# Products of zeros in five waits of TensorE between the channel attention and the transformer

## The edit

Four new groups of products of zeros, of 2, 3, 1 and 1, are issued ahead of the waits for the row transposes, the column transposes, the convolution and the channel transposes. Ahead of the first turning of the tokens there are 11 instead of 5. That is 13 products more, and nothing else differs.

```diff
-WARM = 8, 2, 5, 4, 3, 5, 2, 1
+WARM = 8, 2, 5, 4, 3, 11, 2, 1
+FILL = 2, 3, 1, 1
...
         def tensor(pe):
+            keep_warm(nc, m, 5, FILL[0])
             for b in range(U):
                 pe.wait_ge(m.s_xpw[b], 1)
...
                 nc.tensor.transpose(ps[0:QW, x // 4, P * (x % 4):P * (x % 4 + 1)], pixels[:, x, :], m.ident).then_inc(s_row, 1)
+            keep_warm(nc, m, 5, FILL[1])
             pe.wait_ge(s_rowk, 4)
...
                 ins.then_inc(s_col, 1)
+            keep_warm(nc, m, 5, FILL[2])
             pe.wait_ge(m.s_win, 16 * CG)
...
                 ins.then_inc(s_cv, 1)
+            keep_warm(nc, m, 3, FILL[3])
             pe.wait_ge(s_cvk, REG)
```

## The computation

```python
def _L1_conv_ref(x, pw_w, ...):
    y = einsum('bchw,oc->bohw', x, pw_w)
    x_pw = bn(y, ...) + x
    out = bn(dwconv(x_pw, dwk_w), ...)                 # depthwise 13 x 13
    out = out + bn(x_pw * dw1_w.reshape(1, -1, 1, 1), ...)
    return gelu(out, approximate=False)
# then tokens (N = 256 an image, C = 96): layernorm, attention of 6 heads, layernorm, 4 experts, twice
```

## Baseline

| what | us |
|---|---|
| median of 3 runs | 149.97 (148.38 to 151.41) |
| profiled execution, its own time | 150.6 |
| its span on the slowest core (6) | 148.8 |
| spans of the eight cores | 144.3 to 148.8 |
| TensorE busy with matmuls | 133.8 (90%) |

### One profiled run, no edit

One profiled execution on the slowest core, in us unless ns is written; L12 is line 12 of the kernel. 1 busy time (PEld: TensorE's weight loads), 2 busy tenths in 40 slices (PEclk: granted clock), 3 DMA queues, 4 the chain that ended last, 5 costly groups with the idle time before them and its releaser, 6 DMA issues.

```text
span 148.8 us, 3451 instructions; the slowest of 8 cores (144.3 to 148.8 us)
## 1 busy us (share of the span) xinstructions
PE 133.8 (90%) x1400; PEld 99.2 (67%) x1400; DVE 94.5 (63%) x279; ACT 73.3 (49%) x154; POOL 45.5 (31%) x71
## 2 busy tenths in 40 slices
PE   6859997977858599999999999999899899999992
PEld 2314453657755297656559999996564657999991
DVE  6439994447474749995455758648888426776522
ACT  3031256456614174656777426484493656552630
POOL 8692003055000500000024577812000020487650
PEclk9999999997799959999999999999999999999998
DMA  5899999700000000000000000000000000000100
GB/s 131 192 260 258 200 187 242 200 13 2 4 4 4 4 2 0 0 0 4 0 0 4 0 0 2 7 0 0 0 0 0 4 0 4 0 0 0 31 0 26
DMA packets 2403, 6.65 MB, mean 45 GB/s; under 512 B 1074, under 2 KB 1298, under 8 KB 2260
## 3 DMA queue, kind: packets, MB, share of 16 engines
q1 hardware_dynamic: 2276, 6.32, 18.3%
q10 hardware_dynamic: 112, 0.12, 0.3%
HBM read 6.24 MB, written 0.20 MB: 43 GB/s over the span
## 4 chain that ended last, share of the span: by engine, by line
PE 62%; DVE 19%; DMA 6%; ACT 4%; issue 4%; POOL 2%; SPq 1%; DVEq 0%; POOLq 0%; ACTq 0%
PE ps L1054 13%; PE ps L1044 12%; DMA fold<-in_fold 6%; DVE ca_qk L507 5%; PE ps L637 5%; DVE tr_max L1358 4%; PE ps L905 4%; PE ps L198 3%; PE ps L990 2%; PE ps L970 2%; PE ps L974 2%; DVE tr_stack L1350 2%; ACT tr_high L1203 2%; PE ps L937 2%; PE ps L887 1%
## 5 line engine op out<-in xcount | busy, mean ns | idle before, releaser
L1251 ACT ACTIVATE tr_hidden<-ps,in 128x256 f32<-128x256 f32 x48 | 19.1, 475 | 18.0 <-PE ps L1044 18.0
L1054 PE MATMUL ps<-in,tr_hidden 128*128 128x96 f32 x192 | 23.2, 273 | 0.0
L1054 PEld LDWEIGHTS ps<-in,tr_hidden 128*128 128x128 f32 x192 | 22.5, 192 | 0.0
L845 POOL TENSOR_SCALAR tr_var<-tr_mv 128x2 f32<-128x2 f32 x8 | 1.9, 234 | 65.4 <-DVE tr_mv L1323 65.4
L198 PE MATMUL ps<-zeros 128*128 128x512 bf16 x63 | 18.8, 412 | 1.2 <-DVE zeros L448 1.2
L1225 ACT ACTIVATE tr_pT<-ps 128x1024 f32<-128x1024 f32 (+2 forms) x12 | 10.9, 917 | 7.9 <-PE ps L974 7.9
L1044 PE MATMUL ps<-tr_x_high,w_high 96*128 96x256 f32 x48 | 14.6, 305 | 0.0
L1044 PE MATMUL ps<-tr_x_low,w_high 96*128 96x256 f32 x48 | 13.8, 287 | 0.0
L1358 DVE TENSOR_REDUCE tr_max<-ps 128x4 f32<-128x1024 f32 (+2 forms) x12 | 12.7, 1083 | 1.4 <-PE ps L941 1.3
L1044 PE MATMUL ps<-tr_x_high,w_low 96*128 96x256 f32 x48 | 13.5, 281 | 0.0
L1452 DVE SCALAR_TENSOR_TENSOR tok<-ps,tr_gates,tok 128x96 f32<-128x96 f32 x32 | 8.7, 309 | 5.1 <-PE ps L1054 4.3
(11 more groups left out here) (194 smaller groups left out, 266.5 us busy)
## 6 DMA issues: line engine op xcount, KB each, us to landing
in<-in_in SPq DMA_DIRECT2D x2, 774.0 KB, 15.5
windows<-in_windows SPq DMA_DIRECT2D x8, 168.0 KB, 11.3
w<-in_w SPq DMA_DIRECT2D x2, 576.0 KB, 13.6
in<-in_in SPq DMA_DIRECT2D x2, 327.8 KB
fold<-in_fold SPq DMA_DIRECT2D x1, 648.0 KB, 8.8
const<-in_const SPq DMA_DIRECT2D x1, 257.0 KB, 9.3
x<-in_x SPq DMA_DIRECT2D x1, 192.0 KB, 3.2
out<-tok SPq DMA_DIRECT2D x2, 96.0 KB, 1.9
```

The source lines that it names most:

```text
L1054: ins = nc.tensor.matmul(ps[:, RES[e % 2], C * t:C * (t + 1)], hid[:, e % 2, c, P * t:P * (t + 1)], m.layers[l].w2[:, HC * e + c, :], star ...
L1251: nc.scalar.activation(hid[:, e % 2, c, :], hidden_slot(step), ACT.Gelu, bias=m.layers[l].b1[:, step:step + 1]).then_inc(s_h[u], 1)
```

## Forecast, written ahead of the run

The prediction took a serial TensorE chain of transposes, evictions and convolution as the bound, with waits ending at VectorE's or ScalarE's last eviction. From 149.97 us it took 1.5 of a possible 2.0: 148.5 us, range 147.0 to 150.3.

## Measured

Faster: a run takes 0.7% less time than it did.

| | before | after |
|---|---|---|
| median, us | 149.25 (20 runs, 148.38 to 160.84) | 148.12 (20 runs, 147.32 to 149.66) |
| ratio to before | | 0.993, 95% interval 0.9907 to 0.9954 |
| profiled execution, its own time | 150.6 | 148.64 |
| its span, slowest core | 148.8 (core 6) | 146.8 (core 7) |

A forecast was written before the change was run, and what follows sets the result against it.

The forecast's parts named there:

- The sum: Whole kernel: 149.97 us less 1.5 us, from half to all of a 2.0 us gain, is 148.5 us.
- The products can bring time only by keeping the clock: TensorE around the change: products of zeros gain only by keeping its clock at 2.4 GHz, at most 2.0 us.
- 1.3 us lost in the convolution at the lower clock: Convolution, core 6: first 221 matmuls took 22.2 ns each against 16.5 at full clock, 1.3 us lost.
- the "issue" wait: Inside the convolution: a 0.65 us wait put down to "issue", which the new products leave unfilled.
- About 1 us lost behind the turning: First score products, behind 1.60 us idle ahead of the first token turning: clock 0.59, an estimated 1 us lost.
- 2.0 us is the bound, and half to all of it comes: Slowest core's span: core 6's 148.8 against core 4's 146.8 us bounds the gain; half to all expected.
- All end before their wait does, nothing is added: New products in TensorE's waits: three 0.64 us in 0.88, six 1.28 us in 1.60; nothing added at full clock.
- The other side: Clock already half at issue: six products take 2.6 us in 1.60, others overrun, 1.3 us more; no separate chance given.

## Looking back

### Why the prediction was right in its time, and where its steps missed

The main cause of the outcome: the four small groups of products ahead of the waits of the convolution block, with the shift of the instruction stream that they bring, all but end the falls of TensorE's clock from 2.4 to 1.2 GHz in the convolution and behind the first turning of the tokens. In the kernel before 203 of 320 cores had a mean clock under 0.993 (40 executions), such a core took 0.9 to 1.0 us longer than the others of its executions (146.2 against 145.3, 146.1 against 145.0), and the slowest core, which is the time, was one of them in 38 of 40. With the change it was 3 of 152 in the first measurement and 2 of 96 in a second, and 1 of 88 with the four groups alone. The time fell from 149.25 to 148.12 us (ratio 0.993, 0.9907 to 0.9954). In the profiled executions the gain of the mean core lies behind the first turning: 3.79 us to the second turning before, 3.14 after, and 0.13 us less from there to the end, while from the first convolution matmul to the first turning it took 14.23 us before and 14.49 after.

The number came out in part by luck. The sum started from 149.97 us, the median of three runs, where 20 runs gave 149.25; and it took off 1.5 us, where 1.05 came. The two errors go opposite ways, and 148.5 stands 0.4 us above the 148.12 measured.

- "The products can bring time only by keeping the clock": the clock was kept, on all eight cores of the stretch in question. That nothing else can bring time was wrong: with the program moved by seven matmuls, by short products in the very first wait, and none of the 13 new ones, the ratio was 0.995 (0.9914 to 0.9986). The move puts a break of 0.67 to 1.22 us, in which TensorE waits for nothing that the profile shows (read as missing instructions), between the two images' token transposes, and the clock then held behind the turning on all eight profiled cores.
- "1.3 us lost in the convolution at the lower clock": the matmuls did take 6.5 to 6.8 us instead of 5.2, but the stretch up to the second part of the channel products took 7.93, 7.90 and 9.39 us (mean 8.41) on the three fallen cores and 8.06 to 8.64 (mean 8.36) on the others. At full clock TensorE breaks off for 0.9 to 1.6 us after 221 matmuls, as though it had run ahead of its instructions; at half clock it breaks off for 0.65 us or not at all. Over the three kernels profiled without the four groups (before, the program moved, the six products alone) it is 8.49 us on nine fallen cores and 8.30 on 15 others. So the term was 0.2 us for a core on the mean, and all of 1.3 us only between the two cores that were compared (9.39 against 8.06). What takes it up on the others is the "issue" wait, which was named, but only as a wait that stays unfilled.
- "About 1 us lost behind the turning": 4.2 to 4.7 us between the two turnings where the clock fell, 3.2 where it held, so 1.0 to 1.5 us, and 0.2 us more from there to the end. Right, a little low.
- "2.0 us is the bound, and half to all of it comes": the bound was the span of the slowest core, which fell twice, less that of core 4, which didn't fall. Between the first convolution matmul and the second turning the two were 2.4 us apart and behind it another 0.5; core 4 made up 0.9 of that by starting its convolution later (36.24 against 35.32 us). So 2.0 us was a chance sum and no bound. And such falls are rare: 9 of 320 cores had a mean clock under 0.98. A fallen core takes 0.9 to 1.0 us more, and without any fall the slowest of eight cores is still over the mean, by when its convolution starts and by the length of its breaks: core 7 of the changed kernel took 146.8 us at a clock of 0.999. Of the 1.5 us counted on, 1.05 came.
- "All end before their wait does, nothing is added": this step failed. It held for the four groups. The 11 products ahead of the turning overran by 0.2 to 0.5 us on all eight cores: 3.68 to 3.98 us from the first token transpose to the turning, against 3.51. They would have fitted (0.30 us were left with the six products alone), but the seven products ahead of them moved the break of 0.65 to 0.95 us to just in front of them. Each group was priced in the waits of the kernel before, as though products didn't move them.
- The other side, 151.3 us by products issued at half clock, didn't come about in the change. It did on one core of eight when the change got four pairs of weight load and matmul more at the start: there the break lies ahead of all four token transposes and lasts 1.9 to 2.4 us, the clock of that core fell behind it, and the 11 products took 3.97 us instead of 2.5 and held up the turning by 1.0 us. That kernel took 150.65 us (ratio 1.0109, 1.008 to 1.0137), and by another way, which the prediction didn't have: on the mean of eight cores the moved break made the stretch from the first convolution matmul to the first turning 1.2 us longer than in the change. The rest of the 2.5 us between the two isn't located.

What stays open: whether the clock behind the turning is kept by the idle time being split, by its place or by the activity before it. The shift alone, the four groups alone and the six products alone each kept it on all eight cores of a profiled execution (the four groups on sixteen), so none of them is needed for it. In the convolution it is clearer: the four groups showed no fall on sixteen cores, the other two kernels fell there on three of eight each. But the groups don't hold the clock wherever the breaks fall: with four pairs more at the start, 30 of 96 cores fell with all groups in place. That the six products hold up the first turning, on top of the four groups, is shown (0.2 to 0.5 us); that they cost time at the end is not (mean span of the cores 145.46 against 145.28 us, measured time 148.45 against 148.27, intervals overlap).

### What to carry to other kernels

Products of zeros in waits pay where rows show a fallen clock behind an idle stretch; price the fall by the length of the whole stretch on fallen and unfallen cores, not by the matmuls, since a faster engine may only wait longer for its instructions. Where TensorE runs hundreds of short matmuls, count them from break to break: every product put ahead moves each later break by one place, and whether a break lands between two independent transposes or ahead of the one on the chain was worth as much here (1.2 us up to the first turning, between two kernels of which one has five short matmuls at the start in place of one long one) as the change itself (1.05 us). Fit the number of products to the wait as it is after the shift, and read the metric's core: the gain is in the slowest of eight, and ends where the next spread takes over.

### What the runs showed of the hardware that was not expected

- TensorE stood still, waiting for nothing that the profile shows, after every 127 or 128 matmuls with their loads in stretches of short matmuls; the count points to the supply of instructions. At full clock the start behind one break follows the start behind the last by 3.45 to 4.10 us, though the work between took as little as 1.6 us (127 channel products and one of 512 columns, 42.37 to 43.98 us in the change with everything four matmuls later). The wait's length is what is left of that, 0.57 to 2.4 us; a clock at half shortened or swallowed it.
- Falls come on some cores and not on others with the same program, in the same execution: 63% of cores before the change. Others, rarer, lie elsewhere and the groups don't reach them: in one execution of the changed kernel core 1 was at 0.50 from 10 to 14 us, before any of the new products, and took 147.7 us:

```profile
8.00:10.00 2.00, 1.47 (x5) 0.57 1.00 250
10.00:12.00 2.00, 2.00 (x3) 0.50 1.01 276
```

(columns: stretch, busy us of TensorE with its matmuls, granted clock, DMA share, GB/s.)
